# Output projection without the store of its sum: residuals land in seven places and are added in place, and GpSimd re-adds and stores the sum during the widening

## The chip, the cores and the metric

One core of a Trainium2 chip runs the whole program. Its engines work side by side and meet at semaphores: TensorE (PE, with its weight loads as PEld), VectorE (DVE), ScalarE (ACT), GpSimd (POOL) and SyncE (SP), which here only issues transfers. Sixteen DMA engines carry the transfers of all issuers. The metric is the device time of one launch in microseconds, the median of several runs.

## The reference

Input `x` is (2, 512, 48, 48) in f32: two images of 512 channels and 2304 positions. It goes through an attention block and then a two-layer perceptron made of 1x1 convolutions:

```
o   = attention(x)                        # top-128 softmax attention, 8 heads of 64
o   = conv1x1(o, Wo, bo) + x              # "mid" in the kernel: 512 channels, 4608 tokens
h1  = relu(batchnorm(conv1x1(o, W1, b1))) # 2048 channels
h2  = batchnorm(conv1x1(h1, W2, b2))
out = h2 + o
```

The sum `o` of the second line is used twice: as the input of the first wide convolution, and as the residual of the last line.

## The kernel before, in words

The program is a row of stages, each closed by a barrier over all engines: `project`, `guess`, `attend` (these three run until about 3588 us), `output_projection` (about 3588 to 3773 us), `widen` (to about 4186 us) and `narrow` (to the end). The change touches `output_projection` and `widen`.

f32 matmuls are made of three products in a reduced format: each operand is split into a high part (a rounded copy) and a low part (the operand minus the high part), and the kernel multiplies high by high, high by low and low by high.

**Output projection (L1149).** The 4608 tokens are cut into 12 chunks of 384 (`CH`); the 512 channels are 4 tiles of 128 (`KT`). For a chunk c:

- SP (`load_o`, L1198) loads the unnormalised attention output `o_raw` (768 KB) and, by two broadcast transfers of 384 KB, the inverse softmax sums `one_over`. There are two places for each, used in turn by even and odd chunks. The wait at L1200 is for the low parts of the chunk before, which were the last readers of the place.
- POOL multiplies the two in four instructions (L1226).
- ACT makes the four high parts `o_hi` (L1253), DVE the four low parts `o_lo` (L1288). Each of these tiles has one place only.
- PE runs 48 matmuls of 384 columns (L1243) into four of eight PSUM banks, in the order of k, so that it can start with tile k when `o_lo` of k is there.
- DVE adds the bias and the residual `x_in` to each of the four banks (L1309) and writes `mid_out`, which has two places. ACT makes the high part `mid_hi` from it (L1263) and issues the store of `mid_out` to `scratch_mid` in device memory (L1264). DVE makes the low part `mid_lo` (L1294). Both parts stay in SBUF for all 4608 tokens, since the widening reads them.

Each engine runs its instructions in the order written. DVE's order within a window c is, by the table `AHEAD`: `o_lo` of chunk c+1 for k = 0 and 1; the wait for PE's end of chunk c; sum 0; `o_lo` for k = 2; sum 1; `mid_lo` 0; `o_lo` for k = 3; sum 2; `mid_lo` 1; sum 3; `mid_lo` 2; `mid_lo` 3. Ahead of each sum stand three waits: its residual has landed, the store that read this place of `mid_out` has landed, and `mid_lo` has read it.

SP's order within a window c is `load_o(c + 1)`, and then four loads of `x_in` (192 KB each) for chunk c, each after the sum of chunk c-1 that used the place (L1210 to L1212). So `load_o` of a chunk stands behind the last sum two windows earlier.

`over_chunks` runs the first eight windows as a hardware loop of two turns with four windows each, and writes the last four out straight.

**Widening (L1326).** For each of 16 blocks of 128 output channels, called items here, PE runs nine chunks of 512 tokens with twelve matmuls each from `mid_hi` and `mid_lo` (L1393). ACT moves each bank out with the bias (L1407; six banks), DVE takes statistics of it (L1432), and a short chain between DVE and ACT gives scale and shift, which ACT applies to the item (L1412). SP stores it. DVE splits the weights of an item two items ahead (L1423, L1425), those of the first two at the start. POOL does nothing here.

**Narrowing (L1466).** It reads `scratch_mid` back as the last residual.

Of the kernel before, what the change touches and what calls it, by code (L numbers as in the profile page):

```python
# [4 lines left out]
F32 = mybir.dt.float32  # L5
# [100 lines left out]
def is_chunk(c, turn):  # L106
    return turn is not None or c < ALL_CHUNKS
# [1035 lines left out]
DVE_RATE = CYCLE * 15  # L1143


AHEAD = ((0, 1), (2,), (3,), ())


def output_projection(nc, t, mid_hi, mid_lo):  # L1149
# [8 lines left out]
    with ctx:  # L1158
# [6 lines left out]
        one_over = sb("one_over", [P, 2, KT, CH])  # L1165
        wo_raw = one_over[:].rearrange("p s k x -> p (s k x)")[:, 0:KT * C].rearrange("p (k o) -> p k o", k=KT)
        o_hi, o_lo = sb("o_hi", [P, KT, CH], F32R), sb("o_lo", [P, KT, CH], F32R)
        x_in = sb("x_in", [P, KT, CH])
        mid_out = sb("mid_out", [P, 2, CH])
        bias_o = sb("bias_o", [P, KT])  # L1170
        banks = [ctx.enter_context(nc.psum_tensor(f"cbank{i}", [P, 512], F32)) for i in range(2 * KT)]
        sums_loaded, sums_inverted, inverse_stored = sem("sums_loaded"), sem("sums_inverted"), sem("inverse_stored")
        w_loaded, w_high, w_split, b_loaded = sem("wo_loaded"), sem("wo_high"), sem("wo_split"), sem("bo_loaded")
        o_loaded = [stream(f"o_loaded{i}", 0, 48) for i in range(2)]
        x_in_loaded = [stream(f"x_in_loaded{i}", 0, 16) for i in range(KT)]
        o_normal = stream("o_normal")
        o_high = stream("o_high")
        o_split = stream("o_split", 2 * KT)
        o_used = stream("o_used", KT)
        mid_made = stream("mid_made", 2 * KT)  # L1180
        mid_high = stream("mid_high")
        mid_split = stream("mid_split", 2)
        mid_stored = [stream(f"mid_stored{i}", 1, 16) for i in range(2)]
        block = ctx.enter_context(nc.Block())
        upto = upto_chunk

        @block.sync
        def _(sp):
            sp.dma_start(all_sums[:], t["sums"].rearrange("h (a x) -> (h a) x", x=ALL_HEADS * N // P)).then_inc(sums_loaded, 16)
            sp.dma_start(wo_raw, t["WoT"].rearrange("(k p) o -> p k o", p=P)).then_inc(w_loaded, 16)  # L1190
            with nc.allow_non_contiguous_dma(reason="512 biases"):
                sp.dma_start(bias_o[:], t["bo"].rearrange("(k p) -> p k", p=P)).then_inc(b_loaded, 16)
            sp.wait_ge(sums_inverted, 1)
            sp.dma_start(t["inverse"].rearrange("h (a x) -> (h a) x", x=ALL_HEADS * N // P), all_sums[:]).then_inc(inverse_stored, 16)
            sp.wait_ge(inverse_stored, 16)
            sp.wait_ge(w_split, KT)

            def load_o(c, turn):  # L1198
                (b, at), s = place(c, turn), c % 2
                sp.wait_ge(o_split.sem, upto(o_split, (c - 1) * KT - 1, KT, turn))  # L1200
                sp.dma_start(o_raw[:, s], o[b, :, :, bass.ds(at, CH)]).then_inc(o_loaded[s].sem, 16)
                for a in range(2):
                    sp.dma_start(one_over[a * D:(a + 1) * D, s], inverse[b, a, :, bass.ds(at, CH)].partition_broadcast(D)).then_inc(o_loaded[s].sem, 16)

            def window(c, turn):
                if is_chunk(c + 1, turn):
                    load_o(c + 1, turn)
                b, at = place(c, turn)
                for n in range(KT):
                    sp.wait_ge(mid_made.sem, upto(mid_made, (c - 1) * KT + n, KT, turn))  # L1210
                    wait_apart(sp)
                    sp.dma_start(x_in[:, n], x[b, :, n, bass.ds(at, CH)]).then_inc(x_in_loaded[n].sem, 16)  # L1212

            load_o(0, None)
            over_chunks(sp, window)

        @block.gpsimd
        def _(pool):
            for st in mid_stored:
                pool.sem_inc(st.sem, st.open)  # L1220

            def window(c, turn):
                s = c % 2
                pool.wait_ge(o_loaded[s].sem, upto(o_loaded[s], c // 2, 0.5, turn))
                for k in range(KT):
                    nc.gpsimd.tensor_tensor(o_raw[:, s, k], o_raw[:, s, k], one_over[:, s, k], ALU.mult).then_inc(o_normal.sem, 1)  # L1226

            over_chunks(pool, window)

        @block.tensor  # L1230
        def _(pe):
            pe.sem_inc(o_used.sem, o_used.open)
            pe.wait_ge(w_split, KT)

            def window(c, turn):
                for k in range(KT):
                    pe.wait_ge(o_split.sem, upto(o_split, c * KT + k, KT, turn))
                    for n in range(KT):
                        out, bank = slice(n * P, (n + 1) * P), banks[c % 2 * KT + n][:, 0:CH]
                        if k == 0:  # L1240
                            pe.wait_ge(mid_made.sem, upto(mid_made, (c - 2) * KT + n, KT, turn))
                        for q, (w, a) in enumerate(((wo_hi, o_hi), (wo_hi, o_lo), (wo_lo, o_hi))):
                            last = nc.tensor.matmul(bank, w[:, k, out], a[:, k], start=k == 0 and q == 0, stop=k == KT - 1 and q == 2)  # L1243
                    last.then_inc(o_used.sem, 1)

            over_chunks(pe, window)

        @block.scalar
        def _(act):
            def o_high_part(c, k, turn):  # L1250
                act.wait_ge(o_normal.sem, upto(o_normal, c * KT + k, KT, turn))
                act.wait_ge(o_used.sem, upto(o_used, (c - 1) * KT + k, KT, turn))
                nc.scalar.activation(o_hi[:, k], o_raw[:, c % 2, k], ACT.Copy).then_inc(o_high.sem, 1)  # L1253

            def window(c, turn):
                b, at = place(c, turn)
                for n in range(KT):
                    for k in AHEAD[n]:
                        if is_chunk(c + 1, turn):
                            o_high_part(c + 1, k, turn)  # L1260
                    act.wait_ge(mid_made.sem, upto(mid_made, c * KT + n, KT, turn))
                    wait_apart(act)
                    nc.scalar.activation(mid_hi[:, n, bass.ds(at + b * N, CH)], mid_out[:, n % 2], ACT.Copy).then_inc(mid_high.sem, 1)  # L1263
                    act.dma_start(t["mid"][n * P:(n + 1) * P, b, bass.ds(at, CH)], mid_out[:, n % 2]).then_inc(mid_stored[n % 2].sem, 16)  # L1264

            for k in range(KT):
                o_high_part(0, k, None)
            over_chunks(act, window)
            for st in mid_stored:
                act.wait_ge(st.sem, st.upto(ALL_CHUNKS * KT // 2 - 1))  # L1270

        @block.vector
        def _(dve):
# [15 lines left out]

            def mid_low_part(c, n, turn):  # L1290
                b, at = place(c, turn)
                here = bass.ds(at + b * N, CH)
                dve.wait_ge(mid_high.sem, upto(mid_high, c * KT + n, KT, turn))
                nc.vector.tensor_tensor(mid_lo[:, n, here], mid_out[:, n % 2], mid_hi[:, n, here].bitcast(F32),  # L1294
                                        ALU.subtract).then_inc(mid_split.sem, 1)

            def window(c, turn):
                for n in range(KT):
                    slot = n % 2
                    for k in AHEAD[n]:  # L1300
                        if is_chunk(c + 1, turn):
                            o_low_part(c + 1, k, turn)
                    if n == 0:
                        dve.wait_ge(o_used.sem, upto(o_used, (c + 1) * KT - 1, KT, turn))
                    dve.wait_ge(x_in_loaded[n].sem, upto(x_in_loaded[n], c, 1, turn))

                    dve.wait_ge(mid_stored[slot].sem, upto(mid_stored[slot], c * 2 + n // 2 - 1, 2, turn))
                    dve.wait_ge(mid_split.sem, upto(mid_split, c * KT + n - 2, KT, turn))
                    nc.vector.scalar_tensor_tensor(mid_out[:, slot], banks[c % 2 * KT + n][:, 0:CH], bias_o[:, n:n + 1], x_in[:, n],  # L1309
                                                   ALU.add, ALU.add).then_inc(mid_made.sem, 1)  # L1310
                    if n:
                        mid_low_part(c, n - 1, turn)
                mid_low_part(c, KT - 1, turn)

            for k in range(KT):
                o_low_part(0, k, None)
            over_chunks(dve, window)


BLOCKS = MLP // P  # L1320
WIDE = 512
WIDE_CHUNKS = TOKENS // WIDE
WIDE_BANKS = 6


def widen(nc, t, mid_hi, mid_lo):  # L1326

    ctx = ExitStack()
    with ctx:
# [4 lines left out]
        w_hi, w_lo = sb("w1_hi", [P, 2, KT, P], F32R), sb("w1_lo", [P, 2, KT, P], F32R)  # L1334
        h = sb("h", [P, 2, WIDE_CHUNKS, WIDE])
        bias, gain, offset = (sb(n, [P, BLOCKS]) for n in ("bias1", "gain1", "offset1"))
        stats = sb("stats1", [P, 2, WIDE_CHUNKS, 6])
        moments = sb("moments1", [P, 2, 2])
        spread = sb("spread1", [P, 2])
# [8 lines left out]
        var_made, root_made, scales_made = stream("var_made1"), stream("root_made1"), stream("scales_made1")  # L1348
        normalised = stream("normalised1", 2)
        stored = [stream(f"stored1_{i}", 1, 16) for i in range(2)]  # L1350
        own_dve = sem("down_dve")
        block = ctx.enter_context(nc.Block())
        w1 = t["W1T"].rearrange("(k p) o -> p k o", p=P)
# [7 lines left out]
        def _(sp):  # L1361
# [16 lines left out]
                sp.dma_start(t["h"][last * P:(last + 1) * P, :], h[:, s].rearrange("p c x -> p (c x)")).then_inc(stored[s].sem, 16)  # L1378
            for st in stored:
                sp.wait_ge(st.sem, st.upto(BLOCKS // 2 - 1))  # L1380

        @block.tensor
        def _(pe):
# [296 lines left out]
```

## Time and profile before

| | us |
|---|---|
| median of 3 runs | 4633.79 (4630.85 to 4636.11) |
| the profiled execution | 4634.74 |
| its span | 4633.0 |
| PE busy in the span | 4122.8 (89%) |
| DVE busy | 3542.2 (76%) |
| ACT busy | 3175.7 (69%) |
| POOL busy | 1550.2 (33%) |
| mean granted TensorE clock | 0.956 of full speed |

The span is the traced stretch of one execution, from the first to the last instruction; the execution's own time is 1.74 us longer. Start times in all rows are microseconds from the span's start. A busy share is a mean over the whole span; the rows below are of two stages that take 0.6 of the 4.6 milliseconds.

### The profile page before, as it was taken

How to read it: one execution, taken by the hardware profiler on the slowest of the kernel's cores; microseconds unless marked ns; L12 is line 12 of the kernel's file. 1: busy time of each engine (PE TensorE's matmuls, PEld its weight loads, DVE VectorE, ACT ScalarE, POOL GpSimd, SP SyncE). 2: the span in 40 equal slices, each digit the busy share in tenths (PEclk: the TensorE clock that was granted, in tenths of full speed). 3: DMA queues.
4: the chain of work that ended last, by engine and by line, in shares of the span. 5: the costliest groups of instructions: out<-in, count | busy, mean ns of one | idle time of the engine just before them, and what ended most of it. 6: DMA issues, size and time to landing. Idle time of an engine off the chain costs nothing. (4 is left out here: it accounts for less than half of the span.)

```text
span 4633.0 us, 78565 instructions
## 1 busy us (share of the span) xinstructions
PE 4122.8 (89%) x22836; PEld 3146.3 (68%) x22836; DVE 3542.2 (76%) x6423; ACT 3175.7 (69%) x3382; POOL 1550.2 (33%) x3930
## 2 busy tenths in 40 slices
PE   8997699999979999999687999997998679998996
PEld 7884566666656666666455666665665678888996
DVE  5555799999989989999898999899996543335455
ACT  1220799999979999999687999997996234440002
POOL 0000345555535454555343445443443310000000
PEclk9998699999989999999898999998999889998998
DMA  5542112102111111120101122020100752225334
GB/s 175 161 148 66 43 29 49 47 26 49 32 38 47 29 47 28 47 49 26 41 23 43 28 47 49 26 48 22 46 25 14 217 150 101 103 109 182 94 95 175
DMA packets 253453, 321.46 MB, mean 69 GB/s; under 512 B 105936, under 2 KB 237360, under 8 KB 247792
## 3 DMA queue, kind: packets, MB, share of 16 engines
q1 hardware_dynamic: 241168, 286.83, 21.8%
q0 software_dynamic: 4832, 19.40, 1.3%
q10 hardware_dynamic: 6912, 9.44, 0.6%
q8 instruction: 166, 2.72, 0.2%
q14 instruction: 375, 3.07, 0.2%
HBM read 202.04 MB, written 113.54 MB: 68 GB/s over the span
## 5 line engine op out<-in xcount | busy, mean ns | idle before, releaser
L858 ACT ACTIVATE marks<-scores,now 128x2304 fp8e5<-128x2304 f32 x864 | 1914.1, 2215 | 175.6 <-POOL now L692 126.5
L789 PE MATMUL ps_o<-probs,vals 128*65 128x384 f32 x3456 | 1276.7, 492 | 155.7 <-ACT probs L865 155.4
L755 PE MATMUL ps_s<-keys,q_rows 128*128 128x384 f32 x3456 | 798.0, 367 | 52.5 <-DVE scores L928 31.6
L928 DVE TENSOR_SCALAR_CACHE_REDUCE scores<-ps_s 128x1152 f32<-128x1152 f32 x576 | 778.2, 1351 | 86.9 <-PE ps_s L755 86.1
L789 PEld LDWEIGHTS ps_o<-probs,vals 128*65 128x65 f32 x3456 | 436.0, 137 | 541.1 <-issue 327.6
L768 PE MATMUL ps_t<-q_cols,keys 128*128 128x384 f32 x1728 | 791.4, 458 | 9.9 <-issue 9.9
L951 DVE MAX8 segment_top<-low 128x8 f32<-128x576 f32 x1152 | 787.5, 746 | 0.4
L944 DVE SCALAR_TENSOR_TENSOR low<-marks,scores 128x2304 f32<-128x2304 fp8e5 x288 | 737.2, 2560 | 27.1 <-issue 17.7
L865 ACT ACTIVATE probs<-ps_t 128x768 f32<-128x768 f32 x864 | 691.2, 800 | 31.4 <-PE ps_t L779 31.2
L755 PEld LDWEIGHTS ps_s<-keys,q_rows 128*128 128x128 f32 x3456 | 609.0, 195 | 96.8 <-issue 41.3
L771 PE MATMUL ps_t<-q_cols,keys_one 66*128 66x384 f32 x1728 | 587.7, 340 | 0.0
L778 PE MATMUL ps_t<-unit,marks 128*128 128x128 fp8e5 x3456 | 393.9, 223 | 119.4 <-DVE marks L1099 119.4
L768 PEld LDWEIGHTS ps_t<-q_cols,keys 128*128 128x128 f32 x1728 | 331.4, 192 | 139.8 <-issue 138.5
L778 PEld LDWEIGHTS ps_t<-unit,marks 128*128 128x128 fp8e5 x3456 | 234.4, 98 | 265.8 <-issue 265.8
L771 PEld LDWEIGHTS ps_t<-q_cols,keys_one 66*128 66x128 f32 x1728 | 331.2, 192 | 88.4 <-issue 0.3
L599 POOL TENSOR_SCALAR now<-count 128x3 f32<-128x3 f32 x192 | 78.8, 411 | 779.2 <-ACT marks L858 779.1
L779 PE MATMUL ps_t<-minus_unit,steep_marks 128*128 128x128 bf16 x1728 | 336.7, 220 | 0.0
L1547 POOL DMA_DIRECT2D out<-y x16 | 8.7, 542 | 861.3 <-DVE y L1637 861.3
L1575 ACT ACTIVATE y<-ebank,bias 128x384 f32 x48 | 24.0, 582 | 396.1 <-PE ebank L1563 396.1
L871 ACT ACTIVATE steep_marks<-scores,steep_kth 128x2304 bf16<-128x2304 f32 x96 | 211.8, 2206 | 119.3 <-DVE steep_kth L1114 119.3
L1432 DVE BATCH_NORM_STATS2 stats<-h 128x6 f32<-128x512 f32 x144 | 96.9, 691 | 253.5 <-ACT h L1407 252.9
L1563 PE MATMUL ebank<-h_hi,w_hi 128*128 128x384 f32 x768 | 258.1, 336 | 22.2 <-DVE h_lo L1601 22.2
(245 smaller groups left out, 7095.8 us busy)
## 6 DMA issues: line engine op xcount, KB each, us to landing
scratch_h<-h SPq DMA_DIRECT2D x16, 2304.0 KB, 7.6
h_raw<-scratch_h SPq DMA_DIRECT2D x192, 192.0 KB, 2.4
q_rows<-scratch_q_hi SPq DMA_DIRECT2D x192, 96.0 KB, 2.4
q_rows<-scratch_q_lo SPq DMA_DIRECT2D x192, 96.0 KB, 2.5
q_cols<-scratch_q_hi SPq DMA_DIRECT2D x192, 96.0 KB, 2.5
x_raw<-in_x POOLq DMA_DIRECT2D x12, 768.0 KB, 5.4
scratch_q_hi<-part_hi SPq DMA_DIRECT2D x48, 192.0 KB, 1.9
scratch_q_lo<-part_lo SPq DMA_DIRECT2D x48, 192.0 KB, 1.9
```

Of the source, the lines that this page charges most:

```text
L755: last = nc.tensor.matmul(ps_s[:, c, 0:UQ], q_rows[:, u % 2, part, j * P:(j + 1) * P], keys[:, u // UNITS_PER_HEAD % 2, (h * 3 + c) * UQ:( ...
L768: nc.tensor.matmul(bank[:, c, 0:UQ], keys[:, head, chunks[c]], q_cols[:, u % 2, 0], start=True, stop=False)
L771: nc.tensor.matmul(bank[:, c, 0:UQ], keys_one[:, head, chunks[c]], q_cols[0:D + 2, u % 2, 1], start=False, stop=False)
L778: nc.tensor.matmul(bank[:, c, j * P:(j + 1) * P], marks[:, u % RING * UNIT + j, chunks[c]], unit8[:], start=False, stop=False)
L779: last = nc.tensor.matmul(bank[:, c, NEAR_TILES * P:UQ], steep_marks[:, u % 2, chunks[c]], minus_unit[:], start=False, stop=True)
L789: last = nc.tensor.matmul(ps_o[0:D + 1, 0:UQ], vals[:, head, 2 * p + c], probs[:, (u * CHUNK_PAIRS + p) % 2, c], start=p == 0 and c == 0, ...
L858: nc.scalar.activation(marks[:, u % RING * UNIT + j], kept_scores(u, j), ACT.Sign, bias=now[:, u % RING, j, 0:1], scale=-1.0, accum_out=co ...
L865: nc.scalar.activation(probs[:, n], ps_t[n][:, :, 0:UQ], ACT.Exp, scale=1.0 / RANGE).then_inc(exped.sem, 1)
L928: nc.vector.tensor_scalar(kept_scores(u, j)[:, h * (N // 2):(h + 1) * (N // 2)].rearrange("p (c x) -> p c x", c=3), ps_s[:, :, 0:UQ], 1.0, ...
L944: nc.vector.scalar_tensor_tensor(low[:], marks[:, u % RING * UNIT + j], 0.0, kept_scores(u, j), ALU.min, ALU.add).then_inc(own.sem, own.one())
L951: last = nc.vector.max(segment_top[:, j, s], low[:, s * SEGMENT:(s + 1) * SEGMENT])
L1563: last = nc.tensor.matmul(bank, w[:, k, out], a[:, k % 4], start=k == 0 and q == 0, stop=k == K2 - 1 and q == 2)
```

## The change

`x_in` goes; `mid_out` grows from two to seven places (`RESIDUALS`). The residual number i (chunk i // 4, tile i % 4) is loaded straight into place i % 7 of `mid_out`, and DVE's sum reads and overwrites that place. SP loads seven residuals at the start, and each later one after `mid_lo` of residual i - 7 has read the place. ACT no longer stores `mid_out`, and DVE no longer waits for such a store, nor for `mid_split` ahead of a sum. SP now issues the first two `load_o` at the start and `load_o(c + 2)` at the head of window c. All four engines' windows are written out straight for all 12 chunks in place of the loop.

In the widening POOL gets a program: 16 times, it adds `mid_hi` and `mid_lo` over 1152 tokens of one channel tile into one of two places of `mid_sum` and issues the store of it to `scratch_mid` from its own queue.

```diff
+RESIDUALS = 7
...
-        x_in = sb("x_in", [P, KT, CH])
-        mid_out = sb("mid_out", [P, 2, CH])
+        mid_out = sb("mid_out", [P, RESIDUALS, CH])
...
+            def load_residual(i):
+                b, at = place(i // KT, None)
+                slot = i % RESIDUALS
+                if i >= RESIDUALS:
+                    sp.wait_ge(mid_split.sem, mid_split.upto(i - RESIDUALS))
+                    wait_apart(sp)
+                sp.dma_start(mid_out[:, slot], x[b, :, i % KT, at:at + CH]).then_inc(x_in_loaded[slot].sem, 16)
+
             def window(c, turn):
-                if is_chunk(c + 1, turn):
-                    load_o(c + 1, turn)
-                b, at = place(c, turn)
-                for n in range(KT):
-                    sp.wait_ge(mid_made.sem, upto(mid_made, (c - 1) * KT + n, KT, turn))
-                    wait_apart(sp)
-                    sp.dma_start(x_in[:, n], x[b, :, n, bass.ds(at, CH)]).then_inc(x_in_loaded[n].sem, 16)
+                if c + 2 < ALL_CHUNKS:
+                    load_o(c + 2, turn)
+                for i in range(c * KT + RESIDUALS, min((c + 1) * KT + RESIDUALS, ALL_CHUNKS * KT)):
+                    load_residual(i)
 
             load_o(0, None)
-            over_chunks(sp, window)
+            load_o(1, None)
+            for i in range(RESIDUALS):
+                load_residual(i)
+            all_chunks(window)
...
-                    nc.scalar.activation(mid_hi[:, n, bass.ds(at + b * N, CH)], mid_out[:, n % 2], ACT.Copy).then_inc(mid_high.sem, 1)
-                    act.dma_start(t["mid"][n * P:(n + 1) * P, b, bass.ds(at, CH)], mid_out[:, n % 2]).then_inc(mid_stored[n % 2].sem, 16)
+                    slot = (c * KT + n) % RESIDUALS
+                    nc.scalar.activation(mid_hi[:, n, b * N + at:b * N + at + CH], mid_out[:, slot], ACT.Copy).then_inc(mid_high.sem, 1)
...
-                    dve.wait_ge(x_in_loaded[n].sem, upto(x_in_loaded[n], c, 1, turn))
-
-                    dve.wait_ge(mid_stored[slot].sem, upto(mid_stored[slot], c * 2 + n // 2 - 1, 2, turn))
-                    dve.wait_ge(mid_split.sem, upto(mid_split, c * KT + n - 2, KT, turn))
-                    nc.vector.scalar_tensor_tensor(mid_out[:, slot], banks[c % 2 * KT + n][:, 0:CH], bias_o[:, n:n + 1], x_in[:, n],
+                    dve.wait_ge(x_in_loaded[slot].sem, x_in_loaded[slot].upto((c * KT + n) // RESIDUALS))
+                    nc.vector.scalar_tensor_tensor(mid_out[:, slot], banks[c % 2 * KT + n][:, 0:CH], bias_o[:, n:n + 1], mid_out[:, slot],
...
+        @block.gpsimd
+        def _(pool):
+            mid = t["mid"].rearrange("(k p) b n -> p k (b n)", p=P)
+            for i in range(SUMS):
+                n, cols, slot = i % KT, slice(i // KT * SUM_COLS, (i // KT + 1) * SUM_COLS), i % 2
+                if i >= 2:
+                    pool.wait_ge(mid_stored[slot].sem, mid_stored[slot].upto(i // 2 - 1))
+                nc.gpsimd.tensor_tensor(mid_sum[:, slot], mid_hi[:, n, cols].bitcast(F32), mid_lo[:, n, cols].bitcast(F32), ALU.add).then_inc(mid_added, 1)
+                pool.wait_ge(mid_added, i + 1)
+                pool.dma_start(mid[:, n, cols], mid_sum[:, slot]).then_inc(mid_stored[slot].sem, 16)
+            for st in mid_stored:
+                pool.wait_ge(st.sem, st.upto(SUMS // 2 - 1))
```

Here `SUM_COLS` is 1152 and `SUMS` is 16, and `all_chunks(window)` calls `window(c, None)` for the 12 values of c.

## Rows read from the trace of the kernel before

**Rows 1.** Stretches: us; busy (count) of PE, PEld, DVE, ACT, POOL; clock; DMA share; GB/s
```profile
3600.00:3620.00 20.00, 8.87 (x41) 8.87 (x42) 5.56 (x6) 3.15 (x6) 8.76 (x8) 0.63 0.99 260
3689.00:3703.00 14.00, 10.51 (x50) 10.20 (x51) 8.16 (x14) 4.09 (x8) 4.83 (x4) 0.88 0.83 239
3756.00:3765.00 9.00, 8.59 (x48) 8.27 (x48) 5.68 (x11) 3.10 (x6) 0.00 (x0) 1.00 0.60 169
3880.00:3980.00 100.00, 100.00 (x443) 82.81 (x442) 35.09 (x74) 47.68 (x50) 0.00 (x0) 1.00 0.28 105
```

**Rows 2.** Waits, 3600 to 3777 us: waiter, releaser: total us, times, longest
```profile
PE cbank L1243 <- DVE o_lo L1288: 60.5, 11, 25.2
DVE mid_out L1309 <- DMA scratch_mid<-mid_out: 36.7, 14, 4.5
```

**Rows 3.** DVE in order of time: start, us, what [idle before <- releaser]
```profile
3611.18 1.10 DVE L1288 TENSOR_TENSOR o_lo<-o_raw,o_hi 128x384 fp32r<-128x384 f32 x1 [0.18 <-ACT o_hi L1253]
...
3621.76 0.62 DVE L1309 SCALAR_TENSOR_TENSOR mid_out<-cbank,bias_o,x_in 128x384 f32<-128x384 f32 x1 [2.56 <-PE cbank L1243]
...
3629.09 0.62 DVE L1309 SCALAR_TENSOR_TENSOR mid_out<-cbank,bias_o,x_in 128x384 f32<-128x384 f32 x1 [0.59 <-DMA scratch_mid<-mid_out]
...
3630.55 0.56 DVE L1294 TENSOR_TENSOR mid_lo<-mid_out,mid_hi 128x384 f32 x1 [0.38 <-ACT mid_hi L1263]
...
3730.13 0.60 DVE L1309 SCALAR_TENSOR_TENSOR mid_out<-cbank,bias_o,x_in 128x384 f32<-128x384 f32 x1
...
3738.06 0.62 DVE L1309 SCALAR_TENSOR_TENSOR mid_out<-cbank,bias_o,x_in 128x384 f32<-128x384 f32 x1 [3.41 <-DMA scratch_mid<-mid_out]
...
3739.33 0.62 DVE L1309 SCALAR_TENSOR_TENSOR mid_out<-cbank,bias_o,x_in 128x384 f32<-128x384 f32 x1
3739.86 1.89 DVE L1294 TENSOR_TENSOR mid_lo<-mid_out,mid_hi 128x384 fp32r<-128x384 f32 x2
...
3743.41 0.60 DVE L1309 SCALAR_TENSOR_TENSOR mid_out<-cbank,bias_o,x_in 128x384 f32<-128x384 f32 x1
...
3751.84 0.62 DVE L1309 SCALAR_TENSOR_TENSOR mid_out<-cbank,bias_o,x_in 128x384 f32<-128x384 f32 x1 [3.95 <-DMA scratch_mid<-mid_out]
...
3756.33 0.61 DVE L1309 SCALAR_TENSOR_TENSOR mid_out<-cbank,bias_o,x_in 128x384 f32<-128x384 f32 x1
...
3766.99 0.62 DVE L1309 SCALAR_TENSOR_TENSOR mid_out<-cbank,bias_o,x_in 128x384 f32<-128x384 f32 x1 [1.26 <-DMA scratch_mid<-mid_out]
...
3770.95 0.56 DVE L1294 TENSOR_TENSOR mid_lo<-mid_out,mid_hi 128x384 fp32r<-128x384 f32 x1 [0.19 <-ACT mid_hi L1263]
3775.73 0.43 DVE L1423 CAST w_hi<-w_raw 128x512 fp32r<-128x512 f32 x1 [4.22 <-DMA w_raw<-in_W1T]
```

**Rows 4.** SP's queue in order of time: issues of load_o, and the widening's first
```profile
3614.45 0.38 SPq L1201 DMA_DIRECT2D o_raw<-scratch_o  x1
...
3740.40 0.43 SPq L1201 DMA_DIRECT2D o_raw<-scratch_o  x1
...
3772.91 0.93 SPq L1365 DMA_DIRECT2D w_raw<-in_W1T  x2
```

**Rows 5.** POOL in order of time, output projection
```profile
3608.64 4.50 POOL L1226 TENSOR_TENSOR o_raw<-o_raw,one_over 128x384 f32<-128x384 f32 x4 [62.20 <-DMA one_over<-scratch_inverse]
...
3622.53 4.56 POOL L1226 TENSOR_TENSOR o_raw<-o_raw,one_over 128x384 f32<-128x384 f32 x4 [3.74 <-DMA one_over<-scratch_inverse]
...
3750.46 4.60 POOL L1226 TENSOR_TENSOR o_raw<-o_raw,one_over 128x384 f32<-128x384 f32 x4 [7.85 <-DMA one_over<-scratch_inverse]
```

**Rows 6.** Instructions on o_raw: duration ns min/median/max, first and last start us
```profile
L1226 POOL TENSOR_TENSOR o_raw<-o_raw,one_over x48: 992/1307/1385, 3608.6 to 3753.7; 128x384 f32<-128x384 f32 x48
...
L1288 DVE TENSOR_TENSOR o_lo<-o_raw,o_hi x48: 546/559/1351, 3610.3 to 3760.5; 128x384 fp32r<-128x384 f32 x48
```

**Rows 7.** DMA issues of the whole span: engine, count, KB each, median us to landing
```profile
scratch_mid<-mid_out ACTq DMA_DIRECT2D x48, 192.0 KB, 3.8
out<-y POOLq DMA_DIRECT2D x16, 576.0 KB, 5.5
```

More of the change, by code:

```diff
@@ L1174, in output_projection @@
         o_loaded = [stream(f"o_loaded{i}", 0, 48) for i in range(2)]
-        x_in_loaded = [stream(f"x_in_loaded{i}", 0, 16) for i in range(KT)]
+        x_in_loaded = [stream(f"x_in_loaded{i}", 0, 16) for i in range(RESIDUALS)]
         o_normal = stream("o_normal")
@@ L1181, in output_projection, with all_chunks @@
         mid_high = stream("mid_high")
-        mid_split = stream("mid_split", 2)
-        mid_stored = [stream(f"mid_stored{i}", 1, 16) for i in range(2)]
+        mid_split = stream("mid_split", RESIDUALS)
         block = ctx.enter_context(nc.Block())
         upto = upto_chunk
+        def all_chunks(window):
+            for c in range(ALL_CHUNKS):
+                window(c, None)
         @block.sync
@@ L1203, in load_o @@
                     sp.dma_start(one_over[a * D:(a + 1) * D, s], inverse[b, a, :, bass.ds(at, CH)].partition_broadcast(D)).then_inc(o_loaded[s].sem, 16)
-            def window(c, turn):
-                if is_chunk(c + 1, turn):
-                    load_o(c + 1, turn)
-                b, at = place(c, turn)
-                for n in range(KT):
-                    sp.wait_ge(mid_made.sem, upto(mid_made, (c - 1) * KT + n, KT, turn))
-                    wait_apart(sp)
-                    sp.dma_start(x_in[:, n], x[b, :, n, bass.ds(at, CH)]).then_inc(x_in_loaded[n].sem, 16)
+            def load_residual(i):
[5 more added lines that the diff above has]
+                sp.dma_start(mid_out[:, slot], x[b, :, i % KT, at:at + CH]).then_inc(x_in_loaded[slot].sem, 16)
+            def window(c, turn):
+                if c + 2 < ALL_CHUNKS:
+                    load_o(c + 2, turn)
+                for i in range(c * KT + RESIDUALS, min((c + 1) * KT + RESIDUALS, ALL_CHUNKS * KT)):
+                    load_residual(i)
             load_o(0, None)
-            over_chunks(sp, window)
+            load_o(1, None)
+            for i in range(RESIDUALS):
+                load_residual(i)
+            all_chunks(window)
         @block.gpsimd
         def _(pool):
-            for st in mid_stored:
-                pool.sem_inc(st.sem, st.open)
             def window(c, turn):
@@ L1226, in window @@
                     nc.gpsimd.tensor_tensor(o_raw[:, s, k], o_raw[:, s, k], one_over[:, s, k], ALU.mult).then_inc(o_normal.sem, 1)
-            over_chunks(pool, window)
+            all_chunks(window)
         @block.tensor
@@ L1244, in window @@
                     last.then_inc(o_used.sem, 1)
-            over_chunks(pe, window)
+            all_chunks(window)
         @block.scalar
@@ L1262, in window @@
                     wait_apart(act)
-                    nc.scalar.activation(mid_hi[:, n, bass.ds(at + b * N, CH)], mid_out[:, n % 2], ACT.Copy).then_inc(mid_high.sem, 1)
-                    act.dma_start(t["mid"][n * P:(n + 1) * P, b, bass.ds(at, CH)], mid_out[:, n % 2]).then_inc(mid_stored[n % 2].sem, 16)
+                    slot = (c * KT + n) % RESIDUALS
+                    nc.scalar.activation(mid_hi[:, n, b * N + at:b * N + at + CH], mid_out[:, slot], ACT.Copy).then_inc(mid_high.sem, 1)
             for k in range(KT):
                 o_high_part(0, k, None)
-            over_chunks(act, window)
-            for st in mid_stored:
-                act.wait_ge(st.sem, st.upto(ALL_CHUNKS * KT // 2 - 1))
+            all_chunks(window)
         @block.vector
@@ L1291, in mid_low_part @@
                 b, at = place(c, turn)
-                here = bass.ds(at + b * N, CH)
+                here = slice(b * N + at, b * N + at + CH)
                 dve.wait_ge(mid_high.sem, upto(mid_high, c * KT + n, KT, turn))
-                nc.vector.tensor_tensor(mid_lo[:, n, here], mid_out[:, n % 2], mid_hi[:, n, here].bitcast(F32),
+                nc.vector.tensor_tensor(mid_lo[:, n, here], mid_out[:, (c * KT + n) % RESIDUALS], mid_hi[:, n, here].bitcast(F32),
                                         ALU.subtract).then_inc(mid_split.sem, 1)
@@ L1298, in window @@
                 for n in range(KT):
-                    slot = n % 2
+                    slot = (c * KT + n) % RESIDUALS
                     for k in AHEAD[n]:
@@ L1316, in _ @@
                 o_low_part(0, k, None)
-            over_chunks(dve, window)
+            all_chunks(window)
 BLOCKS = MLP // P
@@ L1323 @@
 WIDE_BANKS = 6
+SUM_COLS = N // 2
+SUMS = TOKENS // SUM_COLS * KT
 def widen(nc, t, mid_hi, mid_lo):
@@ L1336, in widen @@
         bias, gain, offset = (sb(n, [P, BLOCKS]) for n in ("bias1", "gain1", "offset1"))
+        mid_sum = sb("mid_sum", [P, 2, SUM_COLS])
         stats = sb("stats1", [P, 2, WIDE_CHUNKS, 6])
@@ L1350, in widen @@
         stored = [stream(f"stored1_{i}", 1, 16) for i in range(2)]
+        mid_added = sem("mid_added")
+        mid_stored = [stream(f"mid_stored{i}", 0, 16) for i in range(2)]
         own_dve = sem("down_dve")
```

## The prediction

> **What bounds the kernel now.** I read the busy time by stretch first, then the waits, then DVE, SP and POOL in order of time. In the widening PE is busy for all of the 100 us shown at full clock while DVE has work for 35 us [rows 1]: that stage goes at PE's pace, and POOL is free. The output projection is another matter. In 14 us of its middle PE is busy 10.5, DVE 8.2, ACT 4.1 and POOL 4.8; only the DMA engines are near their limit, at a share of 0.83. At its head they are full: share 0.99, 260 GB/s [rows 1].
>
> The waits say how this reaches the engines. Beside the 25.2 us until the first chunk is there, PE waits for `o_lo` of DVE; and DVE waits 36.7 us in 14 pieces, ahead of its sums, for the store of `mid_out` [rows 2]. In the time order it is the third sum of a chunk that waits: 3.41 us at 3738.06, 3.95 at 3751.84 [rows 3]. The store that it waits for is of the first sum of that chunk, which began 7.9 and 8.4 us before, and it was issued behind the 1.57 MB of the next `load_o`; the median landing of such a store is 3.8 us [rows 7]. So the stage is a ring of DVE's sums, stores and loads. Let s(c) be the start of chunk c's first sum: s(0) 3621.76, s(8) 3730.13, s(9) 3743.41, s(10) 3756.33 [rows 3]. From s(0) to s(10) a chunk takes 134.57 / 10 = 13.5 us, which is what the change can shorten.
>
> **The change, part by part.** I look for the next ring once the store is gone.
>
> Ring 1, DVE alone: window 8 takes 13.28 us with a stall of 3.41, window 9 12.92 with 3.95 [rows 3]. Without the stalls 9.9 and 9.0. Both were written out straight already. I take 9.0, the one in which POOL's multiplies overlap DVE less.
>
> Ring 2, the load of o. The next-but-one `load_o` is issued behind the last load of a residual, which waits for the last `mid_lo` of the chunk (before: for its last sum). So chunk c+3 is loaded from the last `mid_lo` of chunk c on, and DVE must make its first two low parts ahead of s(c+2). Over two chunks:
> - s(c) to the end of the last `mid_lo`: 3739.86 + 1.89 - 3730.13 - 3.41 = 8.2 us [rows 3]. The last two `mid_lo` took 1.89 there beside POOL and would take about 1.3 without (0.56 each and a wait of 0.19, as at 3770.95): 7.6 to 8.2, I take 7.6.
> - to the issue: 3740.40 - (3739.33 + 0.62) = 0.45 us, one load of a residual included [rows 3, 4].
> - issue to POOL's start: 8.08 us for 3614.45 to 3622.53, when no store was about, and 10.06 for 3740.40 to 3750.46 [rows 4, 5]. In the second, four stores of 192 KB fell, 0.79 MB, which is 3.0 us at 260 GB/s [rows 1]: 7.0 without them. Range 7.0 to 10.06; I take 8.1, measured without stores.
> - POOL's start to the end of the second `o_lo`: 3611.18 + 1.10 - 3608.64 = 3.64 us [rows 3, 5], say 3.7. It holds a contended `o_lo` already.
>
> The sum is 19.85 us for two chunks, 9.9 for one. Ring 3, PE: 8.6 us for 48 matmuls at full clock [rows 1], and the low clock after a pause costs some more, but PE starts a chunk on `o_lo` 0, over a microsecond ahead of s(c), and would end by about s(c) + 8.7. Ring 4, bytes: 3 x 0.786 = 2.36 MB a chunk without the store, 9.1 us at 260 GB/s. Ring 2 is the longest, and ring 4 leaves little below it.
>
> The course: s(0) 3621.8 as before, since `load_o(0)` still leads and seven loads of residuals behind `load_o(1)` instead of four cost the DMA engines 2.3 us that nobody waits for at once. Window 0 has a slower course of DVE than later ones, and a stall of 0.59: its last `mid_lo` ends at 3630.55 + 0.56 - 0.59 = 3630.5 [rows 3]. s(2) = 3630.5 + 0.45 + 8.1 + 3.7 = 3642.8. s(10) = 3642.8 + 4 x 19.85 = 3722.2. Chunk 11 is only PE's work: 8.8 us before (3756.33 to about 3765.1), 8.5 now. The last four sums and low parts took 6.4 us, of which 1.26 and some 0.4 were store waits [rows 3]: 4.8 now. End 3735.5 against 3770.95 + 0.56 = 3771.5. Gain 36.0 us.
>
> Costed at nothing or little:
> - The end barrier waited for the last store, issued about a microsecond before DVE's end; SP's first issue of the widening is 1.4 us after that end [rows 3, 4]. Gain 0 to 1.0, I take 0.5.
> - ACT's 48 issues of stores run beside ACT's activations; below nothing by at most 0.1 us a chunk in ring 1.
> - Loops written out: windows 8 to 11 were already, and they run faster (13.28 and 12.92 us against a mean of 13.5). No gain counted in ring 2.
> - POOL's 16 sums over 1152 columns: no such row. Three multiplies of 384 take 3.0 to 4.1 us [rows 6]. 16 x 3.5 = 56 us, in pairs of places behind stores of 576 KB that land in 5.5 us [rows 7]: done after some 75 us, three of the widening's 16 items. Nothing waits for them but the stage's end. The moved 9.4 MB fall where the DMA share is 0.28 [rows 1]. Cover: PE's queue of an item takes 108 x 100 / 443 = 24.4 us, DVE's work in it 8.6 us.
> - The head of the widening has no such cover. DVE's first cast at 3775.73 comes 2.8 us after the stage opens [rows 3, 4], when POOL's first sum is just ending, and PE's start waits for the low part behind it. The nearest row is `o_lo`: 0.56 us alone, at most 1.35 beside POOL's multiplies [rows 6]. Cost 0 to 5.4 us (below), I take 0.5, the delay of one such contact less its overlap.
>
> Total: -36.0 - 0.5 + 0.5 = -36.0 us. The profiled execution took 4634.74 us, so 4598.7; it stands 0.95 above the median of 4633.79, which gives 4597.8, say 4598.
>
> A rule against the change: `o_lo` stretches from 0.56 to at most 1.35 us beside multiplies of 0.99 to 1.39 us [rows 6]. The Trainium skill ("SBUF — State Buffer", "Who interferes with whom") says that VectorE with two SBUF inputs and GpSimd reading SBUF share a port under an exclusive lock, and that the loser blocks for the whole instruction. The trace agrees with it, as far as it goes: no `o_lo` lost more than one multiply lasts. By the skill's rule an instruction of 3 to 4 us is a worse neighbour than one of 1.2, and the head of the widening would cost what rival D works out from rows, not the 0.5 us of my sum.
>
> **The rivals.**
> - A, the load of o is the next ring: 4598.
> - B, the landing does not shorten: the two broadcast loads, not the stores, set the 10.06 us. Then the ring is 7.6 + 0.45 + 10.06 + 3.7 = 21.8, s(2) is 2.0 later and s(10) 2.0 + 4 x 2.0 = 9.8 later: 4608. For it: the share was 0.83, not 1. Against it: 8.08 us at the head, with residuals in the queue.
> - C, ring 1 decides, with a landing of 7.0 us: s(2) 3641.7, then 9.0 to 9.4 a chunk: s(10) 3715, 7 us earlier: 4591. Against it: 2.36 MB in 9.0 us is all that the DMA engines gave when full.
> - D, DVE's first splits lose against POOL at the widening's head. POOL's sums of 3.0 to 4.1 us start with the stage at 3772.9. The first ends at 3775.9 to 3777.0, up to 1.3 us after the cast would start; the low part can meet the second whole, 4.1 us: 5.4 us, 4603. For it: the stretched `o_lo`. Against it: the issue of the first store leaves a gap in which DVE gets in.
> - E, the change is swallowed: residuals or `load_o` now wait in one SP queue behind `mid_lo`, and the ring stays at 13.3. It takes a landing of 2 x 13.3 - 11.75 = 14.9 us, where the waits show none: 4630 to 4636. Against it: 10.06 with stores about.
> - F, slower than before: POOL's sums shut DVE out for their whole length through the widening. At most 16 x 4.1 = 66 us of DVE's time go so. If all fell in one item, DVE would need 66 + 8.6 us where PE has 24.4 and six banks of cushion, 6 x 24.4 / 9 = 16.3 us: PE loses 34, with D's 5.4 some 39 us, against 36 won: 4637. It decides once DVE is shut out for over some 63 us in one stretch of a chain of waits. Against it: the sums must pause for their stores, and no `o_lo` beside the multiplies lost more than 0.8 us [rows 6].
>
> **How the numbers follow.** A 0.56, B 0.15, C 0.10, D 0.11, E 0.05, F 0.03. What a measurement of this kernel can tell from no change is about 0.2%, 9.3 us, so A to D are all faster: 0.92. E is the same: 0.05. F: 0.03. For the range, C with the whole barrier gain ends at 4589, and B with D at 4613; I go 2 us below and 1 above for the gaps of the estimates: 4587 to 4614.
>
> **What would show it.** No wait of DVE for a store in the stage; the last `mid_lo` at about 3735.5; first sums pairwise 19.9 us apart over two chunks, and unevenly so, 9 and 10.9; `load_o` to POOL's start about 8.1 us; a small idle of DVE ahead of the first `o_lo` of a chunk, for a high part and behind it for the loads; GB/s of 230 to 240 as before. 16 sums of POOL in the first 75 us of the widening, PE there at 24.4 us an item. The forecast is wrong if the sums wait for residuals, if the chunk time stays above 12 us, if DVE's statistics fall behind so far that PE stops, or if DVE's first cast in the widening begins more than 6 us after the last `mid_lo` (4.22 before [rows 3]).

## The result, and the profile after

The changed kernel takes 4607.05 us (4603.79 to 4609.34, 4 runs) against 4634.95 before (4 runs): a ratio of 0.9939, 95% interval 0.9926 to 0.9952. That is 27.9 us faster; the forecast was 4598, range 4587 to 4614. The profiled execution took 4603.79 us (span 4602.1), 30.9 us less than the one before, of which 3.4 us lie ahead of the stage and have nothing to do with it: the store of the inverse sums (L1194 before) is issued at 3593.18 before and at 3589.73 here. In all kernels below that moment wanders between 3588 and 3595. So three lengths are used from here on: **S**, from that issue to the end of the last `mid_lo`; **H**, from there to the widening's first matmul; and the chunk time, (s(10) - s(0)) / 10.

| | S | H | chunk time |
|---|---|---|---|
| before | 178.3 | 5.5 | 13.5 |
| forecast | 142.3 | 5.5 | 10.0 |
| after | 147.3 | 7.7 | 10.9 |

Busy time by stretch, after (columns as in [rows 1]; two stretches of the output projection, one of the widening):

```profile
3682.00:3703.80 21.80, 17.70 (x101) 17.06 (x100) 16.66 (x25) 7.96 (x16) 9.95 (x10) 1.00 0.80 214
3703.80:3714.40 10.60, 8.65 (x50) 8.33 (x49) 7.10 (x13) 3.98 (x8) 4.56 (x5) 1.00 0.83 228
3845.00:3945.00 100.00, 100.00 (x443) 82.87 (x442) 34.62 (x71) 47.23 (x49) 0.00 (x0) 1.00 0.28 105
```

Late in the stage a chunk passes in 10.6 us, against 13.5 in the mean before. The DMA share is still 0.80 to 0.83, for fewer bytes are moved in less time; at 214 to 228 GB/s it is a little under the 230 to 240 of the forecast. The widening once its head is over is the same: 443 matmuls in 100 us.

Waits in the output projection, after (as [rows 2]):

```profile
POOL o_raw L1234 <- DMA one_over<-scratch_inverse: 127.1, 12, 60.7
...
DVE o_lo L1294 <- ACT o_hi L1261: 46.1, 40, 9.8
ACT o_hi L1261 <- POOL o_raw L1234: 42.7, 18, 21.6
PE cbank L1251 <- DVE o_lo L1294: 40.3, 10, 23.6
...
DVE mid_out L1312 <- PE cbank L1251: 2.6, 2, 2.2
```

DVE's wait for a store is gone, no wait for a residual has come, and PE's wait for `o_lo` fell from 60.5 to 40.3 us [rows 2]. Read upward, the lines are the chain now in force: PE waits for `o_lo`, that for `o_hi`, that for POOL, and POOL for the loads. DVE, SP and POOL in order of time, late in the stage (three lists, one behind the other):

```profile
3699.86 0.56 DVE L1300 TENSOR_TENSOR mid_lo<-mid_out,mid_hi 128x384 fp32r<-128x384 f32 x1 [0.19 <-ACT mid_hi L1272]
3701.87 0.78 DVE L1294 TENSOR_TENSOR o_lo<-o_raw,o_hi 128x384 fp32r<-128x384 f32 x1 [1.45 <-ACT o_hi L1261]
...
3703.86 0.60 DVE L1312 SCALAR_TENSOR_TENSOR mid_out<-cbank,bias_o,mid_out 128x384 f32<-128x384 f32 x1
...
3714.42 0.60 DVE L1312 SCALAR_TENSOR_TENSOR mid_out<-cbank,bias_o,mid_out 128x384 f32<-128x384 f32 x1
...
3700.88 0.43 SPq L1204 DMA_DIRECT2D o_raw<-scratch_o  x1
...
3710.85 4.52 POOL L1234 TENSOR_TENSOR o_raw<-o_raw,one_over 128x384 f32<-128x384 f32 x4 [6.04 <-DMA one_over<-scratch_inverse]
```

This is the forecast's ring, link by link: the last `mid_lo` of chunk 7 ends at 3700.42, `load_o` of chunk 10 is issued 0.46 us later, POOL starts 9.97 us after that, and the first sum of chunk 9 comes 3.57 us behind it. In this round only the third link is longer than in the sum, where it had 8.1 us. In earlier rounds the first link is longer too, for `mid_lo` meets GpSimd's multiplies there, as in this line of chunk 2, where two of them took 2.13 us and not 1.3:

```profile
3644.67 2.13 DVE L1300 TENSOR_TENSOR mid_lo<-mid_out,mid_hi 128x384 fp32r<-128x384 f32 x2
```

And the head of the widening, after (DVE and then POOL, where [rows 3] had one cast of 0.43 us):

```profile
3741.77 2.13 DVE L1444 CAST w_hi<-w_raw 128x512 fp32r<-128x512 f32 x1 [4.72 <-DMA w_raw<-in_W1T]
3743.94 0.69 DVE L1446 TENSOR_TENSOR w_lo<-w_raw,w_hi 128x512 fp32r<-128x512 f32 x1
3744.55 2.94 DVE L1444 CAST w_hi<-w_raw 128x512 fp32r<-128x512 f32 x1
...
3740.98 2.63 POOL L1397 TENSOR_TENSOR mid_sum<-mid_hi,mid_lo 128x1152 f32<-128x1152 f32 x1
3743.92 0.57 POOL L1399 DMA_DIRECT2D scratch_mid<-mid_sum  x1 [0.31 <-POOL mid_sum L1397]
3744.53 2.67 POOL L1397 TENSOR_TENSOR mid_sum<-mid_hi,mid_lo 128x1152 f32<-128x1152 f32 x1
```

The first cast ends 0.29 us after POOL's second sum (3743.90 against 3743.61), the second cast 0.29 us after the third sum (3747.49 against 3747.20). Between the two, `w_lo` gets in at its usual 0.69 us.

### The profile page after: what moved, and what is told of

It reads as the page before. It is cut to its first block and busy times, and to the rows that moved or that the text cites. A ratio compares the mean times of both kernels' runs of the same rounds, so it can differ in the third digit from the quotient of the medians.

```text
span 4602.1 us, 78071 instructions
## 1 busy us (share of the span) xinstructions
PE 4113.4 (89%) x22836; PEld 3141.9 (68%) x22836; DVE 3549.8 (77%) x6423; ACT 3171.9 (69%) x3382; POOL 1532.0 (33%) x3962
```

## The experiments

Ratios are to the kernel before, from runs on the same chip. S of one program differs from profile to profile: the changed kernel gave 147.3 and 149.8, and two kernels that share its output projection 151.5 and 152.5. So one profile's S is good to some 3 us, while H and the length of single instructions repeat to 0.1 us where the weights land alike.

**Bytes or the wait?** `e4_store_back` puts the store back into the seven places:

```diff
+                    act.dma_start(t["mid"][n * P:(n + 1) * P, b, at:at + CH], mid_out[:, slot]).then_inc(x_in_loaded[slot].sem, 16)
...
+                    sp.wait_ge(x_in_loaded[slot].sem, x_in_loaded[slot].upto(2 * (i // RESIDUALS) - 1))
```

> The changed kernel, but the sum is stored by ScalarE from the seven places in the output projection as before, and GpSimd's sums and stores in the widening are gone; a place is loaded again once its store has landed. So the two-place wait is gone and the 9.4 MB are still there. I measure S, from the issue of the store of the inverse sums to the end of the last mid_lo: 178.3 us before, 147.3 after the change. Theory (the stage is held by the load of o, whose landing is set by the bytes in the queues): 3.15 MB a chunk at 240 to 260 GB/s are 12.1 to 13.1 us a chunk, S 160 to 172, time 4619 to 4631. Rival (only the wait for one of two places cost time, bytes are free): S 147 to 151, time within 3 us of the changed kernel.

4621.83 us, 0.9976 (0.9966 to 0.9985); S 162.4, H 5.5, 12.2 us a chunk. S and the time lie where the theory had them. DVE no longer waits ahead of a sum, and still half the gain is missing; what holds the stage now is the load of o.

```profile
POOL o_raw L1235 <- DMA one_over<-scratch_inverse: 55.3, 7, 9.8
DVE o_lo L1298 <- ACT o_hi L1262: 38.0, 31, 5.2
```

But this does not show that the bytes did it, for the edit also puts a new wait into the ring. The load into the place of a chunk's last sum must now wait until the store of that sum has landed, and `load_o` stands behind it in SP's queue (SP's waits in the stage, by the releaser; then ACT's issue of such a store, the last `mid_lo` and the next `load_o`):

```profile
SPq L51 <- DMA scratch_mid<-mid_out: 80.5, 21, 9.2
...
3708.36 0.33 ACTq L1274 DMA_DIRECT2D scratch_mid<-mid_out  x1
...
3708.90 0.56 DVE L1304 TENSOR_TENSOR mid_lo<-mid_out,mid_hi 128x384 fp32r<-128x384 f32 x1 [0.19 <-ACT mid_hi L1273]
...
3712.60 0.43 SPq L1204 DMA_DIRECT2D o_raw<-scratch_o  x1
```

From the last `mid_lo` to `load_o` pass 3.1 us here, and 3.3 in the mean of nine windows; in the changed kernel it is 0.5. From `load_o` to GpSimd's start pass 10.5 us in the mean of nine, against 9.6 in the changed kernel and 10.6 in the kernel before. Over two chunks this kernel takes 2.6 us more than the changed one: 2.8 by the later issue, 0.9 by the landing, and 1.1 come back on DVE. So the bytes of the store cost about 1 us of a landing, and most of what this kernel loses is the wait that its own edit brings. How much time the bytes alone would cost, with no wait for them anywhere, no run shows.

`e5_before_no_store` does the reverse: the kernel before, its two places, loop and order of SP, minus the store.

```diff
-                    act.dma_start(t["mid"][n * P:(n + 1) * P, b, bass.ds(at, CH)], mid_out[:, n % 2]).then_inc(mid_stored[n % 2].sem, 16)
-                    dve.wait_ge(mid_stored[slot].sem, upto(mid_stored[slot], c * 2 + n // 2 - 1, 2, turn))
```

> The kernel before without the store of the sum and the waits for it: two places, the loop and the order of SP stay. Left out of the computation: the sum never reaches device memory, the last residual is read from another scratch tensor of the same shape and kind. Theory (bytes and the wait for the store were the whole cost, seven places and the straight code are a few us at most): S 150 to 156, time 4606 to 4613. Rival (the seven places and the earlier residuals carry a good part of the gain): S 160 to 170, time 4617 to 4627.

4602.76 us, 0.9928 (0.9911 to 0.9944); S 147.2, H 4.4, 10.6 us a chunk. Better than the theory allowed, and S is that of the full change; `load_o` to GpSimd's start takes 9.3 us in the mean of nine. The seven places, the loading in place and the straight code are not needed for any of it. `e8_four_places` (`RESIDUALS = 4`) says the same from the other side:

> The changed kernel with four places for residuals and sums instead of seven. Theory (the number of places is no part of the gain; a residual issued behind the mid_lo of the same tile one chunk earlier still has over 9 us to land): no wait of DVE for a residual, S 146 to 153. Rival (the deep prefetch matters): waits for mid_out<-in_x appear ahead of the sums, S 157 or more.

S 148.7, no wait for a residual (one run, 4608.49 us).

`e6_before_straight` writes the windows of the kernel before out straight (`over_chunks` replaced in all five programs).

> The kernel before with the twelve windows of the output projection written out straight, nothing else. Theory: its straight windows took 13.1 us where the mean was 13.5, so S falls from 178.3 by 3 to 6 us, time 4629 to 4632. Rival (the loop's back edges and register waits were a large part of what the change took away): S 160 to 168.

4632.30 us, 0.9993 (0.9983 to 1.0003); S 176.9. Neither: 1.4 us, within what a profile can tell; no gain is shown.

**What holds the stage now?** `e1_o_earlier` moves one load in SP's order:

```diff
-                if c + 2 < ALL_CHUNKS:
-                    load_o(c + 2, turn)
-                for i in range(c * KT + RESIDUALS, min((c + 1) * KT + RESIDUALS, ALL_CHUNKS * KT)):
-                    load_residual(i)
+                for i in range(c * KT + RESIDUALS, (c + 1) * KT + RESIDUALS):
+                    if i < ALL_CHUNKS * KT:
+                        load_residual(i)
+                    if i == c * KT + RESIDUALS and c + 3 < ALL_CHUNKS:
+                        load_o(c + 3, turn)
```

> The changed kernel with another order on SP alone: load_o(c + 3) is issued behind the first of window c's four loads of residuals instead of behind the fourth, so it waits for the first mid_lo of chunk c and the low parts of chunk c+1 and no longer for the last mid_lo. It is issued some 2.5 to 3 us earlier after the first sum. Theory (the ring of two chunks over load_o holds the stage): the ring shrinks by that until the bytes hold it, 9.1 us a chunk at 260 GB/s: 9.4 to 9.9 us a chunk in place of 10.9, S 133 to 139 in place of 147.3, time 8 to 14 us below the changed kernel. Rival (the DMA engines already hold it by the bytes; an earlier issue only queues longer): S 144 to 149, landing of the loads 2 us longer, time as the changed kernel.

4597.38 us (4594.90 to 4598.42), 0.9921 (0.9904 to 0.9938); S 139.3, 9.9 us a chunk. The ring over `load_o` was the limit; undoing one wait in it gave 8 to 10 us, though the chunk time stopped at the upper end of what was expected.

`e7_no_broadcast` takes the two broadcast loads away from chunk 2 on:

> The changed kernel in which only chunks 0 and 1 load the broadcast inverse sums; later chunks multiply by the two that are there. Left out of the computation: the right normalisation of chunks 2 to 11. A chunk then moves 1.57 MB in place of 2.36. Theory (bytes in the queue set the landing of load_o): load_o to GpSimd's start 4.5 to 6.5 us in place of 8.6 to 10.6; then DVE's own order holds the stage, 9.0 to 9.3 us a chunk, S 128 to 133. Rival (the landing is latency and not bytes, or DVE beside GpSimd holds it already): S 140 or more.

S 138.0, 9.7 us a chunk, 4601.84 us (2 runs). SP, then POOL:

```profile
3659.67 0.43 SPq L1204 DMA_DIRECT2D o_raw<-scratch_o  x1
...
3664.09 5.04 POOL L1234 TENSOR_TENSOR o_raw<-o_raw,one_over 128x384 f32<-128x384 f32 x4 [4.02 <-DMA o_raw<-scratch_o]
```

The time from `load_o` to GpSimd's start falls from 9.6 us (mean of nine) to 4.3 to 6.0, 4.9 in the mean. So the two broadcast loads make half of it; whether by their 0.79 MB or by their form, this run cannot say. But the chunk time did not go to 9.0 to 9.3, nor stay at 10.9. Something else holds it at 9.7, the same level as in `e1_o_earlier`. `e10_no_multiply` is that kernel with GpSimd's multiplies cut to 8 columns:

```diff
-                    nc.gpsimd.tensor_tensor(o_raw[:, s, k], o_raw[:, s, k], one_over[:, s, k], ALU.mult)
+                    nc.gpsimd.tensor_tensor(o_raw[:, s, k, 0:CH if c < 2 else 8], o_raw[:, s, k, 0:CH if c < 2 else 8], one_over[:, s, k, 0:CH if c < 2 else 8], ALU.mult)
```

> The kernel without the broadcast loads (the run before this one), in which GpSimd also multiplies only 8 of the 384 columns of each tile for chunks 2 to 11. Left out of the computation: the normalisation of those chunks, in effect all of it. Theory (with the loads out of the way the chunk time of 9.7 us is DVE's own order, stretched where its two-input instructions meet a GpSimd multiply): the first sums of two chunks stand 8.2 to 8.8 us apart, no mid_lo or o_lo over 0.8 us after chunk 2, S 124 to 130. Rival (ScalarE's or TensorE's pace sets it): chunk time stays above 9.3 us, S 135 or more.

S 123.9, and 8.32 or 8.33 us for every chunk (one run, 4578.12 us). `mid_lo` over the stage, and DVE's wait for the high parts: in `e7_no_broadcast` first, then in this kernel (durations in ns, min/median/max):

```profile
L1300 DVE TENSOR_TENSOR mid_lo<-mid_out,mid_hi x48: 545/838/1370, 3625.6 to 3731.9; 128x384 fp32r<-128x384 f32 x48
...
DVE o_lo L1294 <- ACT o_hi L1261: 33.4, 28, 10.7
```

```profile
L1300 DVE TENSOR_TENSOR mid_lo<-mid_out,mid_hi x48: 543/549/559, 3618.6 to 3711.5; 128x384 fp32r<-128x384 f32 x48
...
DVE o_lo L1294 <- ACT o_hi L1261: 33.2, 28, 10.3
```

The median `mid_lo` loses 0.29 us to GpSimd and the worst 0.8. Over the stage all `mid_lo` and `o_lo` together take 18.1 us less in this kernel (53.5 against 71.6), 1.5 a chunk, while DVE waits as long for the high parts as before. So it is the meetings on DVE that went, and not a wait for GpSimd's results. The chunk gains 1.3 us, and then PE holds the pace: it is busy for all of the eight chunks from s(2) to s(10), and DVE waits some 0.25 us for it ahead of a first sum.

```profile
3632.59:3699.15 66.56, 66.56 (x386) 66.56 (x385) 49.68 (x96) 30.08 (x64) 7.31 (x32) 1.00 0.64 190
...
3689.56 1.02 DVE L1294 TENSOR_TENSOR o_lo<-o_raw,o_hi 128x384 fp32r<-128x384 f32 x2
3690.83 0.62 DVE L1312 SCALAR_TENSOR_TENSOR mid_out<-cbank,bias_o,mid_out 128x384 f32<-128x384 f32 x1 [0.25 <-PE cbank L1251]
```

So under the ring of the loads (10.9) lies DVE meeting GpSimd (9.7), and under that PE (8.3).

**The head of the widening.** `e2_sums_later` adds one wait:

```diff
             mid = t["mid"].rearrange("(k p) b n -> p k (b n)", p=P)
+            pool.wait_ge(w_split.sem, w_split.upto(1))
```

> The changed kernel, but GpSimd begins its sums in the widening only when the weights of the first two items are split. Theory (a DVE cast there waits for GpSimd's whole sum): both first casts take 0.42 to 0.44 us in place of 2.13 and 2.94, H 4.4 to 5.8 in place of 7.7, time 1 to 3 us below the changed kernel. Rival (DVE's wait has another cause, such as the landing of the weights): H stays at 7 to 8.

H 4.5 us; the casts:

```profile
3749.97 0.43 DVE L1445 CAST w_hi<-w_raw 128x512 fp32r<-128x512 f32 x1 [3.25 <-DMA w_raw<-in_W1T]
3750.44 0.69 DVE L1447 TENSOR_TENSOR w_lo<-w_raw,w_hi 128x512 fp32r<-128x512 f32 x1
```

The mechanism is shown; the time is not: 4609.51 us, 0.9949 (0.9933 to 0.9966), for S was 151.5 in its profile, and 3 us are less than these runs resolve. `e9_no_sums` leaves the sums out altogether:

> The changed kernel without GpSimd's work in the widening. Left out of the computation: the sum never reaches device memory, the last residual is read from another scratch tensor. I measure H, from the end of the last mid_lo to the widening's first matmul: 5.5 us before, 7.7 after the change. Theory (the sums cost only at the stage's head, where DVE's cast waits for one to end): H 5.4 to 5.8, the rest of the widening as long as before within 0.5 us, time 2 us below the changed kernel. Rival (the sums also slow the items after the head, or the end of the kernel): time 4 us or more below. Rival (they cost nothing): H stays at 7.7.

H 4.5 where 5.4 to 5.8 was expected, the rest of the widening 409.3 us (before 409.3, after 408.9), time 4607.81 us, 0.9938 (0.9921 to 0.9955), S 152.5. The sums cost nothing past the head. The 2 us in time did not show, by the same limit.

`e12_after_again` is the changed kernel once more:

> The changed kernel once more, unaltered, beside the others on one chip, to see how far S and H of one program differ between profiles. Theory (two kernels with the same output projection gave S 151.5 and 152.5 where this one gave 147.3, so one profile is good to some 3 us): S 146 to 153, H 6.5 to 9, time 4604 to 4610. Rival (the difference belongs to the programs): S 147.0 to 147.8.

4610.83 us, 0.9948 (0.9931 to 0.9964); S 149.8, H 7.25. Four other kernels with the sums at once have H 7.24 or 7.25 too. Here, as in `e1_o_earlier`, it is `w_lo` that meets the sum (DVE, then POOL):

```profile
3745.55 0.43 DVE L1444 CAST w_hi<-w_raw 128x512 fp32r<-128x512 f32 x1 [3.17 <-DMA w_raw<-in_W1T]
3746.01 3.49 DVE L1446 TENSOR_TENSOR w_lo<-w_raw,w_hi 128x512 fp32r<-128x512 f32 x1
...
3746.31 2.63 POOL L1397 TENSOR_TENSOR mid_sum<-mid_hi,mid_lo 128x1152 f32<-128x1152 f32 x1
```

7.25 - 4.54 = 2.7 us of H, one sum of POOL, 2.6 to 2.7 us long.

**Together.** `e3_both` has the two edits:

> The changed kernel with both edits: load_o(c + 3) behind the first residual of window c, and GpSimd's sums behind the split of the first two items' weights. Theory: the two add, S 133 to 139 and H 4.4 to 5.8, time 4591 to 4597. Rival (bytes hold the output projection): only the head is won, 4604 to 4606.

4597.11 us, 0.9924 (0.9908 to 0.9941); S 138.5, H 6.1, over its bound since the weights landed 1.6 us later than in `e2_sums_later`; both casts took 0.43 and 0.42.

`e11_high_first` adds the table `AHEAD = ((0, 1, 2), (3,), (), ())`:

> The kernel with both edits (load_o earlier, sums later), and the table AHEAD is ((0, 1, 2), (3,), (), ()): the high and low parts of tile 2 of the next chunk come ahead of sum 0 and those of tile 3 ahead of sum 1, on ScalarE and on DVE. Theory (DVE's order holds the stage, and it holds two waits for ScalarE of 1.06 and 0.60 us a chunk which this removes): 8.8 to 9.4 us a chunk, then the bytes hold it; S 129 to 135 in place of 138.5, time 4589 to 4594. Rival (the bytes or the meetings with GpSimd hold it already at 9.8): S 137 to 140, time as with both edits.

4593.47 us (4590.80 to 4602.01), 0.9914 (0.9897 to 0.9931); S 135.2, H 4.55, 9.5 us a chunk; S and the chunk time end just over what was expected (135 and 9.4). One of the two waits is gone, the other stayed at 1.06 us, now for tile 3, whose high part still stands behind `mid_hi` of tile 0. It is the fastest complete kernel here, by the median; its interval overlaps with that of `e3_both`.

## Why the prediction was right, and where its sum was not

The time lies in the range and the mechanism is the one of rival A, the load of o as the next ring. But the point of 4598 was 9 us too low, and that the time came out at the 4608 of rival B is partly chance, as two terms of the sum were short and others gave some back.

- **The ring of the store goes, nothing of the residuals takes its place.** Right: no such wait in the profile; `e5_before_no_store` shows that it is the store alone, bytes and wait. Two chunks went from 26.9 to 21.8 us; the landing gave 1.0 of the 5.1 (10.6 to 9.6 us, means of nine). That the rest was the wait is argued by difference, for no run takes it away alone.
- **Ring 2 is the next one.** Right: the links above, and `e1_o_earlier`. Over two chunks, s(2) to s(10) gives 86.44 / 4 = 21.6 us where 19.85 was forecast. Followed over chunks 2, 4, 6 and 8, the links are 8.2, 0.5, 9.3 and 3.6 us, where the sum had 7.6, 0.45, 8.1 and 3.7. So the term that was mis-sized most is the landing: 8.1 us taken, 9.3 on this chain, 8.6 to 10.6 in all windows with a mean of 9.6. It was read from a moment at the head with no store about. Taking 3.0 us off for the stores was too much, since only 1.0 came. A likely reason, not shown by a run of its own, is that a faster ring packs the other loads closer: the four residuals of a window, 0.79 MB and as much as the four stores had been, are issued within 4.2 to 6.2 us ahead of `load_o` in most windows, where late in the stage before it was 9.5 to 10.1 us. The second short term is DVE's window, taken at the lower end of its 7.6 to 8.2 us, as if its last `mid_lo` met no multiply: 0.6 us. Of the 5.0 us by which S exceeds the forecast, the four double steps make 7.0, the first double step 1.6, and an earlier s(0) and a shorter end give back 3.6. The uneven pairs of 9 and 10.9 us were only like that at first (10.1 and 12.0); late in the stage both are 10.6.
- **Rival B** named 21.8 us for two chunks and 4608 us. In numbers it is the nearest. The part of the two broadcast loads is borne out by `e7_no_broadcast`: without them 4.3 to 6.0 us. But the landing did shorten, to less than the 10.06 us that B kept, and DVE's window makes up the difference.
- **Ring 1, DVE alone, 9.0.** Wrong on both sides: 8.07 us undisturbed (8.32 less PE's 0.25), 9.7 beside GpSimd. The 9.0 was one measured contact with POOL, and at the higher pace GpSimd's multiplies fill half of a chunk (4.9 of 9.7 us in `e7_no_broadcast`) and meet more.
- **The barrier, 0.5 us.** 0.96: SP's first issue of the widening comes 0.44 us after the last `mid_lo` (1.40 before).
- **The head, 0.5 us for POOL against DVE.** Wrong: 2.7 us. The estimate took the delay from instructions that met a multiply of half the length. Rival D had the mechanism and a bound of 5.4. The Trainium skill's rule that the loser waits for the whole instruction ("SBUF — State Buffer", "Who interferes with whom") was the better guide. The trace agrees with it: a `w_lo` of 0.69 us took 3.49 where it met a sum of 2.63.
- **POOL's sums elsewhere at nothing.** Right: the last store is issued 60.6 us after the first sum (16 sums of 2.6 to 2.7 us each, where 3.0 to 4.1 had been scaled up), and PE is unhindered. Rival F falls: DVE's statistics beside the sums (ns, min/median/max) took what they did before, 691 in the mean:

```profile
L1453 DVE BATCH_NORM_STATS2 stats<-h x18: 675/694/695, 3751.9 to 3796.7; 128x6 f32<-128x512 f32 x18
```

- **Straight code, no gain counted.** Right, `e6_before_straight`.

In sum -36.0 forecast, about -28 measured. The profile has 5.0 of the missing 8 us in S, by the landing above all and by DVE's window, and 2.2 in the head; the rest is within the scatter of S.

## What to carry to other kernels

When a transfer is taken out of a full queue, do not size the next landing by a quiet moment of the old trace, nor take all of the removed bytes off it: the other transfers move closer together at the new pace. When a transfer is put back as a test, look at which queue now waits for it, for that wait can outweigh the bytes. Try the removal by itself first: here the store alone carried the whole gain, and one load moved ahead of three others in SP's order gave a further third of it. Work moved to GpSimd cost DVE nothing beside its statistics here, and up to a whole sum beside its casts and its subtractions: start it behind the first short DVE chain of a stage.

## What the runs showed of the hardware

- DVE instructions with two SBUF inputs (`w_lo`, 0.69 alone and 3.49 us) and casts (0.43 alone, 2.13 and 2.94 us) last until after the end of a GpSimd `tensor_tensor` in SBUF that they meet: the casts end 0.29 us after it, the `w_lo` of `e12_after_again` 0.56 us after it. That `w_lo` waits although its row begins 0.30 us ahead of the sum's, so the start times of the rows do not tell which of the two will wait. `BATCH_NORM_STATS2`, with one SBUF input, stayed at 0.69 us in the same stretch. That DVE can lose a whole sum was expected as a risk and priced at 0.5 us; it cost 2.7.
- The two broadcast loads of 384 KB (64 partitions each from one row) add about 4.7 us to the landing of a chunk, nearly as much again as it takes without them (4.3 to 6.0 us, mean 4.9).
- Programs with an identical output projection differ by up to 5 us in S (147.3 to 152.5). What makes the difference, the state of the DMA engines or of the memory, stays open.
